# A transformer stack on eight cores: the order of all steps behind the branch, generated by rules before, as a written table

**Profile.** How to read it: one execution, slowest core, us unless ns; L and a number is a source line. 1 busy time by engine, 2 the same in 40 slices (tenths; PEclk the granted TensorE clock), 3 DMA queues, 4 the chain that set the end, 5 groups by cost and what they waited for, 6 DMA issues and landing times.

```text
span 574.3 us, 8815 instructions; the slowest of 8 cores (571.7 to 574.3 us)
## 1 busy us (share of the span) xinstructions
PE 544.9 (95%) x3202; PEld 347.2 (60%) x3202; DVE 385.0 (67%) x688; ACT 331.4 (58%) x506; POOL 270.9 (47%) x223
## 2 busy tenths in 40 slices
PE   8899999999999999899898899999999998999997
PEld 7644556545655555344555445456667787888886
DVE  5668766887578656968677775884733366966565
ACT  3456655665476545545365656757466656655553
POOL 3167563757264646564232012505334455566663
PEclk9999999999999999899999999999999999999999
DMA  7028043002000000000000000000000000000000
GB/s 179 9 75 257 2 125 113 1 1 73 2 2 1 0 1 1 1 1 1 1 2 0 2 1 1 1 1 1 0 1 2 1 1 0 3 18 2 0 1 26
DMA packets 11474, 13.06 MB, mean 23 GB/s; under 512 B 1408, under 2 KB 8992, under 8 KB 11424
## 3 DMA queue, kind: packets, MB, share of 16 engines
q1 hardware_dynamic: 11424, 12.41, 7.5%
HBM read 11.86 MB, written 0.55 MB: 22 GB/s over the span
## 4 chain that ended last, share of the span: by engine, by line
PE 63%; DVE 19%; ACT 7%; issue 7%; POOL 3%; DMA 1%; SPq 0%; ACTq 0%; POOLq 0%; DVEq 0%
PE ring L1452 36%; PE O L1452 15%; PE Y L1452 9%; DVE nm L1160 4%; DVE nm L1287 3%; ACT th L1042 1%; DVE th L1363 1%; PE Y L1566 1%; ACT nrm L912 1%; DVE st L1122 1%; POOL rstd L795 1%; DVE qk L1154 1%; DVE acc L1422 1%; POOL hs L864 1%; ACT Pt L1004 1%
## 5 line engine op out<-in xcount | busy, mean ns | idle before, releaser
L864 POOL TENSOR_TENSOR hs<-hs,th 128x512 f32<-128x512 f32 x63 | 93.2, 1488 | 96.1 <-DVE th L1363 96.1
L1452 PE MATMUL O<-Pt,V 128*64 128x512 f32 (+1 forms) x512 | 98.4, 609 | 0.0
L941 ACT ACTIVATE Pt<-ring 128x1024 f32<-128x1024 f32 x64 | 65.4, 1022 | 55.9 <-PE ring L1452 54.5
L1363 DVE SCALAR_TENSOR_TENSOR th<-th,ring 128x512 f32<-128x512 f32 x64 | 43.9, 686 | 74.2 <-ACT th L1042 73.8
L1452 PE MATMUL ring<-hT,w 128*128 128x512 f32 (+1 forms) x336 | 89.0, 406 | 1.2 <-DVE hT L1149 0.8
L809 POOL TENSOR_TENSOR PS<-PS,Pt 128x1024 f32<-128x1024 f32 x32 | 77.1, 2408 | 25.7 <-ACT Pt L941 23.7
L1452 PE MATMUL ring<-qk 64*128 64x512 f32 x512 | 83.6, 424 | 5.8 <-DVE nm L1160 4.0
L1287 DVE TENSOR_REDUCE nm<-ring 128x2 f32<-128x1024 f32 x64 | 76.0, 1220 | 19.4 <-PE ring L1452 19.1
L1160 DVE TENSOR_REDUCE nm<-ring 128x2 f32<-128x1024 f32 x64 | 75.6, 1221 | 19.7 <-PE ring L1452 19.4
L1004 ACT ACTIVATE Pt<-ring 128x1024 f32<-128x1024 f32 x64 | 65.2, 1022 | 35.2 <-PE ring L1452 34.9
L1039 ACT ACTIVATE hs<-ring 128x512 f32<-128x512 f32 x63 | 37.6, 597 | 64.3 <-PE ring L1452 64.2
(11 more groups left out here) (208 smaller groups left out, 759.1 us busy)
## 6 DMA issues: line engine op xcount, KB each, us to landing
wgu<-wgu SPq DMA_DIRECT2D x8, 512.0 KB, 8.1
wd<-wd SPq DMA_DIRECT2D x8, 256.0 KB, 8.6
biasd<-tabx SPq DMA_DIRECT2D x1, 2048.0 KB, 12.8
xin<-x SPq DMA_DIRECT2D x4, 256.0 KB, 3.9
Pt<-wqkv SPq DMA_DIRECT2D x3, 256.0 KB, 5.9
out<-acc SPq DMA_DIRECT2D x4, 128.0 KB, 2.3
Pt<-wmod SPq DMA_DIRECT2D x2, 128.0 KB, 5.1
Pt<-wmod SPq DMA_DIRECT2D x1, 256.0 KB, 6.7
```

The costliest lines, as they stand in the source:

```text
L864: pool.tensor_tensor(hs[:, turn(ph, n), :], hs[:, turn(ph, n), :], th[:, n % 2, :], ALU.mult).then_inc(hs_up.sem, 1)
L941: act.activation(Pt[:, jc, :, :], unit(ph, "sc0", p, jc)[:, :, :], EXP, scale=SCALE0).then_inc(p0_up.sem, 1)
L1363: dve.scalar_tensor_tensor(th[:, n % 2, :], th[:, n % 2, :], 1.0, unit(ph, "gu", n)[:, 0, :], ALU.add, ALU.mult).then_inc(gs_up.sem, 1)
L1452: return pe.matmul(o, lhsT, rhs, start=start, stop=stop, **k)
```

**Old kernel.**

- median of 3 runs: 575.28 us (575.02 to 575.42)
- span of the profiled execution, slowest core: 574.3 us (cores: 571.7 to 574.3)
- PE busy: 544.9 us, 95%
- VectorE, ScalarE, GpSimd busy: 385.0, 331.4, 270.9 us
- PE's share of the chain that ended last: 63%

**Computes.**

```python
# layer 0: 8 heads of 64, over 512 positions; then top-1 routing with capacity 100
attn = softmax((h @ Wq) @ (h @ Wk).T * 64 ** -0.5)          # per head
x = x + ga * ((attn @ (h @ Wv)) @ Wout + bout)
x = x + gb * combine(dispatch(h, argmax(h @ w_gate)) @ w_expert + b_expert)
# layer 1: 16 heads of 8, a relative bias added behind the softmax, a norm of the result
attn = softmax(q @ k.T * 128 ** -0.5) + bias[i - j]
x = x + ga * layernorm(attn @ v)
# all 8 experts, weighted
out = sum_e cw[e] * ((silu(h @ w_gate[e]) * (h @ w_up[e])) @ w_down[e])   # 128 -> 512 -> 128
x = x + gb * out
```

**Change tried.** The rules still make the whole list, but from the last batch's step `sc0 0 0` to the end it is replaced by the table `TAIL`, read from left to right. `a` is the core's first own batch, `b` the last; the numbers are those of the step. The table holds the same steps as the list that it replaces, and no step's own instructions change; the units of PSUM are dealt out anew along the new list. Lines of the table that are left out go on in the same manner.

```diff
@@ -39,6 +39,52 @@
 NF = E1 * FC
 WARM, WARM_VE, WARM_RSTD, WARM_HT = 16, 6, 4, 4
 LATE1 = ((), (0,), (1, 2), (3,), (4, 5), (6,), (7,), ())
+
+
+TAIL = """
+b.sc0.0.0 b.sc0.0.1 b.max0.1.0 b.max0.1.1 b.sum0.0.1 a.pv0.3.2 b.max0.1.2 a.pv0.3.3 a.z0.3 b.max0.1.3
+b.sc0.0.2 a.zt.3 b.sc0.0.3 b.mt0.1 a.rzb.3 a.rz0.3 b.proj0.2 b.sum0.0.2 a.out0 b.v0.0 b.v0.1 b.pv0.0.0
+a.ln.1 b.pv0.0.1 b.max0.2.0 b.sum0.0.3 b.sc0.1.0 b.sc0.1.1 b.pv0.0.2 b.sum0.1.1 b.z0.0 b.zt.0 a.lnb.1
+b.sc0.1.2 b.sum0.1.2 b.rzb.0 b.max0.2.1 b.max0.2.2 b.pv0.0.3 b.sc0.1.3 b.max0.2.3 a.ht.1 b.proj0.3 b.mt0.2
+a.gate0 b.pv0.1.0 b.sum0.1.3 b.pv0.1.1 b.pv0.1.2 b.rz0.0 b.pv0.1.3 a.pos a.ln.2 b.sc0.2.0 b.sc0.2.1 a.lnb.2
+b.max0.3.0 b.max0.3.1 b.sum0.2.1 b.z0.1 b.pv0.2.0 b.pv0.2.1 b.max0.3.2 b.max0.3.3 a.ht.2 b.sc0.2.2 b.zt.1
+b.sc0.2.3 b.sum0.2.2 b.sum0.2.3 b.mt0.3 a.proj1.0 b.sc0.3.0 b.sc0.3.1 b.pv0.2.2 b.rzb.1 b.pv0.2.3 a.max1.0.0
+a.max1.0.1 b.sum0.3.1 a.max1.0.2 b.rz0.1 b.pv0.3.0 b.sc0.3.2 b.sc0.3.3 a.max1.0.3 a.max1.0.4 b.z0.2
+a.max1.0.5 b.pv0.3.1 b.pv0.3.2 b.zt.2 b.sum0.3.2 a.max1.0.6 b.sum0.3.3 a.max1.0.7 a.proj1.1 b.pv0.3.3
+a.mt1.0 b.rzb.2 a.v1 a.sc1.0.0.0 a.sc1.0.0.1 b.rz0.2 a.max1.1.0 b.z0.3 b.zt.3 a.sc1.0.1.0 a.max1.1.1 b.rzb.3
+b.rz0.3 a.pv1.0.0 a.max1.1.2 a.max1.1.3 a.sc1.0.1.1 b.out0 a.sc1.0.2.0 a.sc1.0.2.1 a.max1.1.4 a.pv1.0.1
+a.sc1.0.3.0 a.sc1.0.3.1 b.ln.1 a.max1.1.5 a.max1.1.6 b.lnb.1 a.max1.1.7 a.proj1.2 a.pv1.0.2 a.mt1.1
+a.pv1.0.3 a.sc1.1.0.0 a.max1.2.0 a.max1.2.1 a.d1.0 a.sc1.1.0.1 a.max1.2.2 b.ht.1 a.sc1.1.1.0 a.sc1.1.1.1
+a.max1.2.3 a.max1.2.4 a.pv1.1.0 a.sc1.1.2.0 a.sc1.1.2.1 a.max1.2.5 a.pv1.1.1 a.max1.2.6 a.max1.2.7 b.gate0
+a.sc1.1.3.0 a.sc1.1.3.1 a.pv1.1.2 b.pos a.proj1.3 a.pv1.1.3 a.mt1.2 a.tv b.ln.2 a.sc1.2.0.0 a.max1.3.0
+a.sc1.2.0.1 a.max1.3.1 a.sc1.2.1.0 a.nat.0 a.max1.3.2 a.max1.3.3 a.max1.3.4 a.d1.1 a.max1.3.5 a.sc1.2.1.1
...
+a.sc1.3.3.0 b.max1.0.4 b.max1.0.5 a.sc1.3.3.1 a.pv1.3.2 b.max1.0.6 b.max1.0.7 b.proj1.1 a.nat.2 b.mt1.0
+a.pv1.3.3 b.sc1.0.0.0 b.max1.1.0 b.max1.1.1 a.d1.3 b.sc1.0.0.1 b.max1.1.2 b.v1 a.nat.3 b.max1.1.3
+b.sc1.0.1.0 b.sc1.0.1.1 b.pv1.0.0 b.sc1.0.2.0 a.post1 b.sc1.0.2.1 b.max1.1.4 a.norm1 b.max1.1.5 b.pv1.0.1
+b.max1.1.6 b.sc1.0.3.0 b.max1.1.7 a.gain1 a.ln.4 b.pv1.0.2 b.sc1.0.3.1 b.mt1.1 b.proj1.2 b.sc1.1.0.0
+b.sc1.1.0.1 b.pv1.0.3 b.sc1.1.1.0 b.max1.2.0 a.lnb.4 b.max1.2.1 b.max1.2.2 b.d1.0 b.sc1.1.1.1 b.max1.2.3
+a.ht.3 b.pv1.1.0 b.max1.2.4 b.sc1.1.2.0 b.max1.2.5 b.pv1.1.1 b.sc1.1.2.1 a.gu.0 a.weights.2 b.max1.2.6
...
+b.sc1.2.1.1 a.down.2 a.down.3 b.sc1.2.2.0 b.max1.3.1 a.gu.6 a.gu.7 a.down.4 a.down.5 b.max1.3.2 b.sc1.2.2.1
+b.max1.3.3 a.down.6 b.max1.3.4 b.max1.3.5 b.pv1.2.1 b.max1.3.6 b.max1.3.7 a.down.7 b.sc1.2.3.0 a.gu.8
+b.sc1.2.3.1 a.gu.9 b.pv1.2.2 b.mt1.3 b.pv1.2.3 b.d1.2 b.sc1.3.0.0 a.gu.10 b.sc1.3.0.1 a.gu.11 a.down.8
+b.nat.1 a.gu.12 b.sc1.3.1.0 a.down.9 a.down.10 a.down.11 b.sc1.3.1.1 a.gu.13 a.gu.14 a.gu.15 b.pv1.3.0
+a.down.12 a.down.13 b.sc1.3.2.0 a.gu.16 a.down.14 b.sc1.3.2.1 a.down.15 b.pv1.3.1 b.pv1.3.2 a.down.16
+b.sc1.3.3.0 b.sc1.3.3.1 a.gu.17 a.gu.18 a.gu.19 b.nat.2 b.pv1.3.3 b.d1.3 a.gu.20 a.down.17 a.down.18
+a.down.19 b.nat.3 a.gu.21 a.gu.22 b.post1 a.down.20 a.gu.23 b.ln.3 a.down.21 a.gu.24 a.gu.25 a.down.22
+b.norm1.0 b.norm1.1 a.down.23 b.gain1 a.gu.26 a.down.24 b.ln.4 a.gu.27 a.down.25 a.gu.28 a.gu.29 a.down.26
+b.lnb.4.0 b.lnb.4.1 a.down.27 a.gu.30 a.down.28 b.ht.3 a.gu.31 a.down.29 b.gu.0 b.gu.1 a.down.30 a.down.31
+b.gu.2 b.down.0 b.gu.3 b.down.1 b.gu.4 b.route b.down.2 b.gu.5 b.gu.6 b.down.3 b.gu.7 b.down.4 b.gu.8
...
+b.down.23 b.gu.26 b.gu.27 b.down.24 b.down.25 b.gu.28 b.gu.29 b.down.26 b.down.27 b.gu.30 b.gu.31 b.down.28
...
+"""
 
 
 def path_steps(total):
@@ -236,7 +282,16 @@
 
     rest, then = mixture[-2:], mixture_steps(last, True)
     steps += mixture[:-2] + [then[0], rest[0], then[1], rest[1]] + then[2:]
-    return steps
+    join = steps.index((last, ("sc0", 0, 0)))
+    tail = [step_of(word, last) for word in TAIL.split()]
+    assert sorted(map(str, tail)) == sorted(map(str, steps[join:]))
+    return steps[:join] + tail
+
+
+def step_of(word, last):
+
+    which, name, *n = word.split(".")
+    return last - (which == "a"), (name, *map(int, n))
 
 
 def mixture_steps(k, twos=False):
```

More of the change, by code:

```diff
@@ new lines @@
+a.sc1.2.0.1 a.max1.3.1 a.sc1.2.1.0 a.nat.0 a.max1.3.2 a.max1.3.3 a.max1.3.4 a.d1.1 a.max1.3.5 a.sc1.2.1.1
+b.lnb.2 a.max1.3.6 a.pv1.2.0 a.sc1.2.2.0 a.max1.3.7 b.ht.2 a.sc1.2.2.1 a.nat.1 a.pv1.2.1 a.sc1.2.3.0
+a.sc1.2.3.1 b.proj1.0 a.mt1.3 a.pv1.2.2 a.pv1.2.3 a.sc1.3.0.0 a.sc1.3.0.1 a.weights.0 a.sc1.3.1.0 a.d1.2
+b.max1.0.0 a.sc1.3.1.1 b.max1.0.1 a.pv1.3.0 a.sc1.3.2.0 b.max1.0.2 a.sc1.3.2.1 a.pv1.3.1 b.max1.0.3
+a.sc1.3.3.0 b.max1.0.4 b.max1.0.5 a.sc1.3.3.1 a.pv1.3.2 b.max1.0.6 b.max1.0.7 b.proj1.1 a.nat.2 b.mt1.0
@@ new lines @@
+a.gu.1 b.pv1.1.2 a.gu.2 b.tv a.down.0 b.sc1.1.3.0 a.down.1 b.sc1.1.3.1 b.max1.2.7 a.gu.3 b.proj1.3 b.mt1.2
+b.pv1.1.3 a.route b.sc1.2.0.0 b.sc1.2.0.1 a.gu.4 b.nat.0 b.d1.1 b.pv1.2.0 b.sc1.2.1.0 b.max1.3.0 a.gu.5
+b.sc1.2.1.1 a.down.2 a.down.3 b.sc1.2.2.0 b.max1.3.1 a.gu.6 a.gu.7 a.down.4 a.down.5 b.max1.3.2 b.sc1.2.2.1
+b.max1.3.3 a.down.6 b.max1.3.4 b.max1.3.5 b.pv1.2.1 b.max1.3.6 b.max1.3.7 a.down.7 b.sc1.2.3.0 a.gu.8
+b.sc1.2.3.1 a.gu.9 b.pv1.2.2 b.mt1.3 b.pv1.2.3 b.d1.2 b.sc1.3.0.0 a.gu.10 b.sc1.3.0.1 a.gu.11 a.down.8
@@ new lines @@
+b.lnb.4.0 b.lnb.4.1 a.down.27 a.gu.30 a.down.28 b.ht.3 a.gu.31 a.down.29 b.gu.0 b.gu.1 a.down.30 a.down.31
+b.gu.2 b.down.0 b.gu.3 b.down.1 b.gu.4 b.route b.down.2 b.gu.5 b.gu.6 b.down.3 b.gu.7 b.down.4 b.gu.8
+b.down.5 b.gu.9 b.down.6 b.gu.10 b.down.7 b.down.8 b.gu.11 b.gu.12 b.down.9 b.gu.13 b.down.10 b.gu.14
+b.down.11 b.gu.15 b.down.12 b.gu.16 b.down.13 b.down.14 b.gu.17 b.gu.18 b.down.15 b.down.16 b.gu.19 b.gu.20
+b.down.17 b.gu.21 b.down.18 b.gu.22 b.down.19 b.gu.23 b.down.20 b.gu.24 b.down.21 b.down.22 b.gu.25
@@ L44, in path_steps @@
+b.down.23 b.gu.26 b.gu.27 b.down.24 b.down.25 b.gu.28 b.gu.29 b.down.26 b.down.27 b.gu.30 b.gu.31 b.down.28
+b.down.29 b.down.30 b.down.31
+"""
 def path_steps(total):
```

**Effect.** New time over old: 0.9736, so faster.

The new order takes 560.04 us (559.87 to 560.39), before 575.35 us in the same session: ratio 0.9736, 95% interval 0.9724 to 0.9747, or 15.3 us less.

What follows compares the result with a forecast made beforehand. The prediction took TensorE, 95% busy, as the bound. Pauses were to give 6 us and 1.5 us, the clock 1 us, in sum 8 to 9 us: 567 us, between 560 and 576 us.

Steps and rivals of the forecast that it cites:

- TensorE is the bound, and the same steps in another order can gain only at its pauses and its clock: From the last batch's first score step to the end: TensorE, 95% busy, keeps its work; only pauses and clock can give time.
- Half of the 11.9 us idle between 225 and 375 us goes, and 1.5 us of the 5.5 us behind it: TensorE's idle time: 6 us go between 225 and 375 us, 1.5 us of 5.5 us from 375 to 500 us.
- The new order scatters more of the maxima between scores and value products: Maxima in runs of two wait for VectorE, 4.1 us in 11 waits; the new order spreads more of them out.
- The idle time that the profile shows is all that there is to gain: Pauses were read as profile idle time: 11.94 us from 225 to 375 us, 2.63 and 2.85 us behind, then none.
- The fall of the clock near 240 us may go, worth 1 us: Clock 0.74 between 240 and 246.6 us; fewer pauses may end the fall, about 2 us at even odds, 1 us.
- Value products in lots change little by themselves: Value steps in a row: a step of four records takes about 1.08 us, with little change from the lots themselves.
- Runs of maxima and lots may raise new waits, to 580 us: Three maxima or four value products in a row: twenty new 0.4 us waits, 580 us; chance of slower by over 0.2%: 0.18.

**Why the prediction was right, and which steps of it missed.**

The main cause of the measured outcome is that TensorE waits less for other engines. Measured from the start of one step to the start of the next, its waits in the reordered tail sink from 35.3 to 21.7 us, 13.6 us of the 15.7 us between two cores of undisturbed clock (15.3 us in the medians). The largest share, 6.9 us, is waits for row maxima that VectorE still reduced (11.6 to 4.7 us). For these maxima runs show it directly, as the first point says; for the other waits it rests on this account of the traces, an estimate.

- **TensorE is the bound, and the same steps in another order can gain only at its pauses and its clock.** The pauses held. The kernel ran from 575.35 to 560.04 us with the same 3202 matmul records. With the order untouched and VectorE taking the maxima of layer 1 and of the last batch over half of their columns, the old order fell by 8.4 us, and the new one only by 2.8 us. So the waits for maxima were there, and the table took 5.6 us of what they were worth.
- **Half of the 11.9 us idle between 225 and 375 us goes, and 1.5 us of the 5.5 us behind it.** About right in sum: 4.6 us and 3.2 us of idle time went from these stretches, 7.8 us against a forecast of 7.5 us. Overlooked was the beginning of the table, from 192 to 225 us, where idle time rose by 1.4 us.
- **The new order scatters more of the maxima between scores and value products.** Only in part. On TensorE 24 of the tail's 76 maxima still stand straight behind another one, 26 before, and there are four runs of three. What grew is the work that TensorE has between a maximum and the next step in the same unit of PSUM: 3.05 us on the mean instead of 2.83 us, an estimate from the cheapest times of the steps between. On the mean VectorE is done with a maximum 2.39 us after its start on TensorE in the kernel after, 2.40 us before, so that 17 maxima and not 26 are read later than that work lasts.
- **The idle time that the profile shows is all that there is to gain.** This step failed, and it is why the time lies 7 us below the forecast of 567 us. That 560.04 us still lies in the range from 560 to 576 us, by 0.04 us, is luck. On undisturbed cores the waits are 35.3 us by starts, of which 18.2 us are shown as idle. Of the 13.6 us of waits that went, 6.3 us were visible (18.2 to 11.9 us). With maxima over half of their columns in the old order no TensorE step changed, and yet TensorE's busy time fell from 544.9 to 540.6 us.
- **The fall of the clock near 240 us may go, worth 1 us.** It did not. It came again at the same place, on seven of eight cores instead of five, at a pause of 1.90 us that the new order itself has, and the mean clock of the slowest core went from 0.997 to 0.994. The one core without it has the same pause and ended at 556.0 us, the others between 556.9 and 558.2 us.
- **Value products in lots change little by themselves.** Roughly so, and not nothing: four value steps in one lot take 3.58 us from start to next start (224.71 to 228.29 us of the kernel after) where one alone between two scores takes 1.01 us. All changes of kind together give 2.1 us. The Trainium skill, "TensorEngine Tiling (Array Packing)", section "Key Properties", says that a change of tiling mode drains TensorE; the 0.46 us between 3.58 and four times 1.01 agree with that, though the number type changes there too, and no run tells the two apart. Fewer changes don't make the time by themselves: with the maxima alone put back into their old places there were 205 changes instead of 219, and the kernel took 586.47 us.
- **Runs of maxima and lots may raise new waits, to 580 us.** New waits came, 1.9 us of a transpose for the unit that ScalarE still copied out and 1.3 us for a projection, and were less than those removed. In a list that is half new they do win: with the value products alone put back into their old places it took 598.97 us.

What stays open is a price for each class of steps. The mixtures (with the steps behind the last score) put back alone cost 7.1 us, yet moved alone in the old order they gave nothing (575.31 us, ratio to before between 0.9988 and 1.0008); the shares do not add up. Value products and maxima were only put back one class at a time, straight behind a score, where neither the old nor the new list has all of them.

**What to carry to other kernels.**

Where one engine is 95% busy and its ends are modelled, measure waits from start to start of equal steps: here that found twice the idle time that the profile showed. To see what a producer's lateness is worth, make the producer faster and leave the order alone. Where one list orders the steps of several engines, as here, moving one class of steps may say little about that class: three such moves lost 39, 26 and 7 us against the whole new list, and a fourth, in the old list, changed nothing. Here the list had to be changed and judged as a whole.

**What the runs showed of the hardware that was not expected.**

TensorE's granted clock fell to 1.2 GHz near 240 us though the engine was not idle there for long: in the kernel after, pauses of 0.78 and 1.90 us lie at the fall on core 1 (granted clock 0.50 from 238 to 244 us), and six records of a score then took 1.65 instead of 0.96 us. A wait on TensorE is thus paid twice where the clock falls with it.

The pauses alone do not decide: core 7 has the same two, 0.79 and 1.93 us, and kept a clock of 1.000. Nor does the sum of the waits: the old order has more of them, 35.3 against 21.7 us, and fell on five of eight cores, the new one on seven. With the maxima alone put back the cores' mean clock was lower still, 0.980 to 0.991 against 0.994 to 1.000 in the new order. What decides between two cores is not shown.
